# Sampling loop: TensorE issues the fourth tap's weight spread, then the output projection, then the second identity product

**Profiler page.** The page is one execution under the profiler, slowest core; times in us unless marked ns, Lnnn a source line. Parts: engine busy times, 40 slices in busy tenths (PEclk is TensorE's granted clock), DMA queues, the critical chain, the costliest instruction groups (busy, mean ns, idle before and its releaser), DMA issues.

```text
span 2708.3 us, 29706 instructions
## 1 busy us (share of the span) xinstructions
PE 2350.3 (87%) x8311; PEld 1223.9 (45%) x8311; DVE 1936.8 (72%) x3325; ACT 1465.3 (54%) x2268; POOL 1014.4 (37%) x967
## 2 busy tenths in 40 slices
PE   3898869899978999996988977799899699999888
PEld 2497535444443333332336964354344333333333
DVE  5545756598867888885755467466988488888755
ACT  2732544485655666663355336237667466666532
POOL 2200009480006667663321000475500277677532
PEclk9989979999989999998998999899999799999989
DMA  4000273400000010013710007433000001001144
GB/s 170 1 1 1 94 260 97 168 0 1 1 1 0 16 32 16 16 32 119 234 40 1 0 1 250 140 105 124 1 0 1 2 1 32 16 16 32 48 117 117
DMA packets 131750, 156.00 MB, mean 58 GB/s; under 512 B 4951, under 2 KB 107743, under 8 KB 128247
## 3 DMA queue, kind: packets, MB, share of 16 engines
q1 hardware_dynamic: 131575, 154.00, 18.5%
HBM read 81.69 MB, written 72.29 MB: 57 GB/s over the span
## 4 chain that ended last, share of the span: by engine, by line
PE 57%; DVE 21%; issue 10%; ACT 6%; DMA 3%; POOL 1%; SPq 1%; DVEq 1%; ACTq 0%; POOLq 0%
PE PSUM L1973 10%; PE PSUM L2151 7%; PE PSUM L697 6%; DVE BIG L814 3%; DVE BIG L839 3%; PE PSUM L1014 3%; PE PSUM L1027 3%; PE PSUM L2016 2%; PE PSUM L2213 2%; PE PSUM L2207 2%; PE PSUM L2030 2%; PE PSUM L2171 2%; PE PSUM L2195 2%; PE PSUM L2033 2%; PE PSUM L1055 2%
## 5 line engine op out<-in xcount | busy, mean ns | idle before, releaser
L814 DVE TENSOR_TENSOR BIG<-PSUM,BIG 128x512 f32<-128x512 f32 x576 | 378.3, 685 | 117.5 <-PE PSUM L1014 74.6
L1078 DVE SCALAR_TENSOR_TENSOR PSUM<-BIG,VECS,PSUM 128x1024 f32<-128x1024 f32 x272 | 350.3, 1288 | 78.6 <-PE PSUM L1973 72.2
L914 POOL TENSOR_TENSOR BIG<-BIG 128x512 f32<-128x512 f32 x256 | 326.0, 1273 | 188.2 <-DVE BIG L860 167.9
L1973 PE MATMUL PSUM<-BIG,WDW 128*128 128x512 f32 x704 | 317.3, 600 | 9.0 <-ACT BIG L1882 9.0
L738 POOL TENSOR_TENSOR BIG<-TOEP,BIG 128x384 f32<-128x384 f32 x84 | 88.2, 1076 | 558.3 <-DVE BIG L1476 558.3
L1014 PE MATMUL PSUM<-BIG,CSTS 128*128 128x512 f32 x512 | 267.3, 603 | 0.0
L1008 PE MATMUL PSUM<-BIG,SELB 120*128 120x512 bf16 x576 | 211.3, 387 | 34.2 <-DVE BIG L814 25.6
L895 POOL TENSOR_TENSOR BIG<-BIG 128x96 f32<-128x96 f32 x192 | 69.3, 390 | 382.7 <-ACT BIG L959 382.7
L1973 PEld LDWEIGHTS PSUM<-BIG,WDW 128*128 128x128 f32 x704 | 132.3, 191 | 168.2 <-issue 157.0
L2151 PE MATMUL PSUM<-BIG 128*128 128x381 f32 (+1 forms) x576 | 189.7, 493 | 15.2 <-DVE BIG L745 15.2
L1008 PEld LDWEIGHTS PSUM<-BIG,SELB 120*128 120x128 bf16 x576 | 55.7, 97 | 243.9 <-DVE BIG L814 150.7
(11 more groups left out here) (357 smaller groups left out, 5199.2 us busy)
## 6 DMA issues: line engine op xcount, KB each, us to landing
spill<-X SPq DMA_DIRECT2D x18, 1024.0 KB, 6.0
back_spill<-BIG SPq DMA_DIRECT2D x32, 576.0 KB, 3.4
X<-x SPq DMA_DIRECT2D x32, 512.0 KB, 7.4
rows_spill<-X SPq DMA_DIRECT2D x64, 256.0 KB, 3.9
out<-BIG SPq DMA_DIRECT2D x64, 256.0 KB, 3.6
BIG<-rows_spill SPq DMA_DIRECT2D x28, 512.0 KB, 5.1
X<-back_spill SPq DMA_DIRECT2D x14, 896.0 KB, 11.5
BIG<-fc SPq DMA_DIRECT2D x8, 1024.0 KB, 9.8
```

The lines of the kernel that those rows point to most:

```text
L814: dve.tensor_tensor(img(o), img(PSUM[:, (k + q) % 2, :]), pch(c, XBASE, dy, dx), ALU.mult).then_inc(df_p, 1)
L914: pool.tensor_tensor(XS[:, k, :], XS[:, k, :], product_buffer(q), ALU.add).then_inc(df_add, 1)
L1078: return dve.scalar_tensor_tensor(out=rows8(to), in0=strip(c, base, dy, dx), scalar=vc(weights, j), in1=rows8(acc), op0=ALU.mult, op1=ALU.add)
L1973: ins = pe.matmul(img(acc[:, h * CH:(h + 1) * CH]), w[:, j - stored, :], strip(c, base, dy, dx)[:, h * ROWS:(h + 1) * ROWS, :], start=(j = ...
```

**Timings so far.**

- time, median of three runs: 2714.27 us (2713.99 to 2717.89)
- profiled execution: 2710.28 us, span 2708.3 us
- TensorE matmuls: 2350.3 us busy, 87%
- VectorE: 1936.8 us busy, 72%
- ScalarE: 1465.3 us busy, 54%
- GpSimd: 1014.4 us busy, 37%
- mean granted TensorE clock: 0.942
- L814, products of the taps: x576, 378.3 us, mean 685 ns
- L1014, identity products: x512 (two instructions each), 267.3 us, mean 603 ns
- L1008, spreads: x576, 211.3 us, mean 387 ns

**Reference program.**

```python
out = tap(y0, x0, (1 - wy) * (1 - wx)) + tap(y0, x0 + 1, (1 - wy) * wx) \
    + tap(y0 + 1, x0, wy * (1 - wx)) + tap(y0 + 1, x0 + 1, wy * wx)
...
def step(hc, inputs):
    dA_t, dBx_t, c = inputs
    hc = dA_t * hc + dBx_t
    return (hc, jnp.einsum('bdn,bn->bd', hc, c))
...
y = _layer_norm(y, out_ln_g, out_ln_b)
return jnp.einsum('bchw,oc->bohw', y, out_proj_w)
```

**Change tried.** In TensorE's order for a tile, `spread(3)` moves from behind the output projection to ahead of it. The order was: spread 2, identity product 0, projection, spread 3, identity product 1. It becomes: spread 2, identity product 0, spread 3, projection, identity product 1. The waits that belong to each instruction go with it, and the instructions themselves are the same.

```diff
--- before.py
+++ after.py
@@ -1022,10 +1022,12 @@
                     pe.matmul(PSUM[:, MB, :], cs("center"), YY, start=True, stop=True).then_inc(sc_cen, 1)
                 spread(2)
                 add_up(0)
+                spread(3)
                 if on(-3):
                     pe.wait_ge(sc_x, after(T - 4))
                     pe.matmul(PSUM[:, OB2, :], WOUT2[:, :], YY, start=True, stop=True).then_inc(sc_proj, 1)
-                for m in range(1, PE_SUMS):
+                add_up(1)
+                for m in range(2, PE_SUMS):
                     spread(2 + m)
                     add_up(m)
                 if on(-1):
```

**Effect.** About level: a run takes 0.47% less time than it did.

The kernel takes 2703.3 us (median of five runs, 2696.09 to 2705.07) against 2713.99 us before (median of five, 2713.03 to 2717.89). The ratio is 0.9953, with a 95% interval of 0.9938 to 0.9968: 12.8 us less by the ratio (2714.0 x 0.0047), 8.7 to 16.8 us by its interval. By the medians alone it is 10.7 us less. The forecast was 2701.5 us, range 2697 to 2707.

The account below looks back on a forecast made before the run. VectorE was taken to set the sampling loop's pace, waiting on TensorE's in-order queue for the second identity product. 58 tiles x 0.22 us = 12.8 us; 2714.3 - 12.8 = 2701.5 us, range 2697 to 2707.

Parts of the forecast that it names:

- The sum: Sampling loop: 58 tiles with both projection and taps, 0.22 us each, 12.8 us less, almost wholly on the path.
- VectorE sets the pace, and waits for the second identity product: Sampling loop: VectorE, busy 88.97 of 100 us, idles 1.04 us before the fourth product; falls to about 0.82 us.
- The spread fits into the wait: TensorE's queue before the projection: 0.2 to 0.3 us free before the release, so the spread fits without delaying the projection.
- What follows shifts with it: After the fourth product: scan, later spreads and products are released by VectorE or shift with it.
- The way to the other side: Projection starts 0.22 us late, gain lost, weight switch adds 6 us: 2720 us; slower by over 0.2% had chance 0.03.

**Why the prediction was right.**

The main cause: the fourth tap's spread left TensorE's queue between the release of the projection's bank (by the residual add of VectorE) and the second identity product, and went into the time in which TensorE waited for that release. VectorE's idle time ahead of the fourth product, which needs that identity product, fell from 1.04 to 0.82 us in a steady tile, and the period from 12.84 to 12.62 us.

- **The sum.** Forecast: 58 tiles x 0.22 us = 12.8 us. Measured in the traces: the two sampling loops went from 795.7 to 782.9 us, 12.8 us, and VectorE's idle time ahead of all tap products from 117.5 to 104.7 us, 12.8 us. By the ratio of the timed runs, 0.9953, it is 12.8 us, between 8.7 and 16.8 us. That all agree to a tenth is partly luck: the two passes gained 6.7 and 6.1 us, and the interval of the timed runs is 8 us wide.
- **VectorE sets the pace, and waits for the second identity product.** It held. With the spread moved as here and the projection moved behind that identity product, the wait vanished from the steady tiles and the kernel took 2659.31 us, ratio 0.9803 to before. So the wait was for what stands ahead of the identity product in the queue, not for TensorE's throughput; with VectorE busy 96.06 of 100 us there, it is VectorE that the loop comes close to.
- **The spread fits into the wait.** It held, with little to spare: the spread starts 0.29 us ahead of the projection and takes 0.22 us of the queue, which leaves 0.07 us. With the spread made three times over (0.65 us) the surplus showed at once: the idle time was 1.07 us and the kernel took 2716.78 us.
- **What follows shifts with it.** It held: nothing further down gave the gain back, for the loops shortened by the whole sum.
- **The way to the other side.** The prediction said that if the spread weren't through before the release, the projection would start 0.22 us late, the whole gain would be given back, and an extra weight switch would add 6 us, 2720 us in all. The late start came, the rest did not. With the projection's wait put ahead of the spread, so that the spread could start only at the release, the projection started 0.23 us behind it, yet the kernel was still 4.1 us faster than before (2707.78 us, ratio 0.9985, 0.9973 to 0.9997), and the loops 5.8 us shorter. There is no extra weight switch in the new order: the profile counts 8311 weight loads before and after. What was overlooked is the projection's own weight load: its pair of matmuls takes 1.13 us where it starts at the release, and 1.02 us where the load can run beside the spread. The 0.10 us a tile between them is what remained of the gain in that run. It isn't a part of the 0.22 us of the changed kernel, where the pair still starts at the release and takes 1.12 us. That the load is the reason is read from the rows and was not tested by itself.
- **The last microseconds.** The medians lie 10.7 us apart and the profiled spans 7.0 us, with 12.8 us gained in the loops. For the spans the difference lies in the stages that weren't changed: they took 5.8 us longer in the trace of the changed kernel, and between 1912.6 and 1922.0 us in five traces with the same code there. In one such stretch, from 620 to 640 us, the granted clock was 1.00 (the 2.4 GHz level) in one execution and 0.83 on average in the other. What sets which of them it is was not tried.

**What to carry to other kernels.**

Where an engine that runs its queue in order waits for a release, look at what stands directly behind the waiting instruction: whatever has its inputs ready and is on the way of the pacing engine belongs ahead of it. What such a move is worth is the moved instruction's share of the queue (here 0.22 us, from the starts of two neighbouring rows) times the tiles, and at most what fits into the wait. If the waiting instruction itself isn't needed soon, moving it behind the urgent one is worth more: here, with the projection behind the identity product, 1.04 us of idle per tile vanished, and 0.2 us came back in another place in every other tile.

**What the runs showed of the hardware.**

- What stands first behind a wait matters. A float32 matmul pair (the projection) and a bfloat16 matmul (the spread) took 1.19 us of the queue behind the wait with the float32 pair first, and 1.09 us with the bfloat16 one first. The weight load of the float32 pair took 188 ns each time and that of the bfloat16 one 96 ns (medians). Rows of the kernel before (duration min/median/max in ns):

```profile
L1027 PEld LDWEIGHTS PSUM<-BIG,WOUT x128: 186/188/190, 851.2 to 2570.5; 128*128 128x128 f32 x128
L1008 PEld LDWEIGHTS PSUM<-BIG,SELB x576: 95/96/152, 815.3 to 2550.6; 120*128 120x128 bf16 x192
```

  The Trainium skill, "TensorE: Matmul & The Clock Gate", section "Weight-path perf modes — Fast Weight Load (FWL) and DoubleRow", says that a faster weight load is used for 128 weights of a type other than float32, and measured it as about twice as fast. The trace agrees in the size, with 188 against 96 ns; no run here shows that this mode is the reason.
- A TensorE that the records show as busy for 93.67 of 100 us was not the limit: the same instructions in another order ran in 11.92 us a tile, the mean of two, instead of 12.84 us. The Trainium skill, "Perfetto Trace Analysis", section "Identifying the Most-Contended Engine", says that the busy share of matmuls is not a good measure of how close a kernel is to the roofline, since they are pipelined. These runs agree: a single float32 matmul is recorded with 0.59 us and a pair of them with 1.02 us, so the second starts 0.43 us behind the first and their records overlap.
- Stages with identical code differed by up to 9.4 us between five executions (1912.6 to 1922.0 us), more than half of what this change gains. The length of the changed loop, read from the trace, showed the gain in each of its two passes (6.7 and 6.1 us), where the two spans showed 7.0 us in all.
